# Sixteen-head attention on one core: the outputs of each head group leave for DRAM, and numerators and softmax sums come back in the layout in which they are divided

## The chip, the cores and the metric

The program runs on one core of a Trainium2 chip. Its time is the device time of one execution in microseconds (us): the median of three runs, beside one execution that was profiled. The core's engines work side by side, each through its own instructions in order: PE (TensorE: matrix products, and transposes through an identity matrix), DVE (VectorE), ACT (ScalarE), POOL (GpSimd) and SP (SyncE), which here only issues DMAs. They wait for one another on semaphores. PE writes into banks of PSUM, DVE and ACT read them.

## The reference, cut to what matters

Input x is [8, 512, 256] (8 rows of 512 tokens, width 256), and the context too. Four blocks follow one another:

```python
x = x + L0_xattn(layernorm(x), ctx)          # attention-free mixing with a position bias
x = x + L0_ffn(layernorm(x))                 # 8 experts, each takes the 512 best tokens
x = x + L1_xattn(layernorm(x), ctx, mask)    # 16 heads of 16, causal mask       <- touched
x = L1_ffn(x):
    x = x + layernorm(attention(x))          # 16 heads of 16, with biases        <- touched
    x = x + layernorm(moe(x))                # 8 experts, each token takes 2
```

The two touched parts compute, for each of the 8 rows,

```python
logits  = q @ k.T * scale                    # per head, 512 x 512
weights = exp(logits - max)                  # L1_xattn: masked first, sum kept above 1e-9
out     = (weights @ v) / weights.sum(-1)    # numerators / sums, 512 x 16 for each head
y       = concat_heads(out) @ Wo
```

Everything that the change moves lies between `weights @ v` and `@ Wo`.

## The kernel before, in words

The function `attention` handles 16 batches one after the other: batches 0 to 7 are the 8 rows of the cross-attention ("context" batches), batches 8 to 15 the 8 rows of the self-attention ("self" batches). A batch is 64 steps, in 4 head groups of 16 steps (4 heads by 4 chunks of 128 queries). A step on PE is one product that only serves the maximum of each query's logits (L2223, banks pm, read by DVE), which runs ahead of the scores, and one product for the scores (L2240, bank ps), which ACT turns into exponentials (L2400). In a context batch the mask enters the scores by a PE product (L2244) or by an ACT copy ahead of it (L2403). Every fourth step four more products multiply weights and values (L2258, bank po). The values carry a column of ones, so po holds for each of a group's 4 heads 16 rows of numerators and one row of sums, 32 rows a head, with the 512 queries along a row. The operands of logits are stacked in three bf16 terms (qstack, kstack); rows 96 to 98 of qstack hold the negated maxima.

What has to be done for the batch besides ("jobs") is put between the steps. `job_table` is a table of (step, bank, name): PE does the job after that step, in bank "a" (emptied by ACT) or "d" (emptied by DVE). Names ending in "+" are for the next batch (turning and projecting its x to q, k, v), in "-" for the batch before. The jobs near the change are:

- `neg1` to `neg3`, at steps 7, 23, 39: PE turns the negated maxima of the group that comes next, DVE copies them to negT, and an SP DMA puts them into qstack ahead of step 16, 32, 48.
- `out0` to `out3`: as soon as ACT has saved po into outT (`save_group`, L2365), PE turns outT with four transposes of 128x128 (L2196), so that queries lie on partitions; DVE takes the reciprocal of the sums and multiplies it onto the numerators (L2627), into the tile att. They stand at steps 20, 36 and 52; out3 is done at step 4 of the following batch.
- `att0-`, `att1-`: att is turned back with four transposes each (L2146) and copied to attT by ACT (L2356), at steps 7 and 9 of the following batch.
- `y0-`, `y1-`: attT times Wo, two pieces each of four products (L2160), at steps 42 and 46 of a context batch, 24 and 27 where the next batch is a self batch, 11 and 14 in the last. DVE adds the result to x (L2641) or to yn.

SP issues all DMAs of this stretch in program order, and what stands behind a waiting issue waits too. In a context batch it issues the next batch's keys (L2041, 8 DMAs from DRAM), neg1, its values and x (L2047, L2030), the first half of its stacked queries (`fill`, L2068, 6 copies of 128 KB from SBUF to SBUF, needed at step 32, where PE begins on the maxima of the next batch), neg2, neg3, the second half and the next batch's first negated maxima. In a self batch a fill is 12 copies, since the keys are stacked in the same way, and the results of the row before are stored (`store_rows`, L2078, `store_prob`, L2084).

The lines quoted stand in the listing:

Of the kernel before, what the change touches and what calls it, by code (L numbers as in the profile page):

```python
# [1802 lines left out]
def job_table(prev_self, next_self):  # L1803

    jobs = [(7, "d", "neg1"), (23, "d", "neg2"), (39, "d", "neg3"),
            (20, "d", "out0"), (36, "d", "out1"), (52, "d", "out2")]
# [74 lines left out]
BEHIND = {"a": ["att0-", "att1-", "u0-", "u1-"], "d": ["out3-", "y0-", "y1-", "logits-"]}  # L1881
# [60 lines left out]
def attention(nc, G, a, opening, head):  # L1942
# [4 lines left out]
    with ExitStack() as ctx:  # L1947
# [14 lines left out]
        outT, rec = st.sb("outT", [P, S]), st.sb("rec", [P, CB, HG])  # L1962
        att, attT = st.sb("att", [P, CB, D]), st.sb("attT", [P, DC, S])
# [19 lines left out]
                 "xn_kept", "spread", "folded", "laid", "prob_ready", "prob_stored", "flagged", "counted", "listed", "summed", "padded"]  # L1983
# [31 lines left out]
        def laid_before(of, i):  # L2015

            whole = of.number * (PER // 2) if not of.self_ else B * (PER // 2)
            return whole + sum(laid(of, k) for k in range(i))

# [3 lines left out]
        with nc.Block() as block:  # L2023

            @block.sync
            def _(sp):
# [68 lines left out]

                def batch(w, par):
                    if w.next_self is False:
# [4 lines left out]
                    negatives(par, 1, w.index("d", "neg1"))  # L2102
                    if w.next_self is False:
# [39 lines left out]
            def _(pe):  # L2143
# [20 lines left out]
                def job(of, bank, name, index, piece=None):  # L2164
# [28 lines left out]
                    elif kind == "out":  # L2193
                        pe.wait_ge(s["o_saved"], past(of.number * NG + i + 1))
                        for t in range(CB):
                            ins = pe.transpose(pj["d"][:, t * P:(t + 1) * P], outT[:, t * P:(t + 1) * P], G["ident"][:])  # L2196
                    elif kind == "att":
                        ins = turn_chunk("a", att, i)
# [73 lines left out]
                def batch(w, par):  # L2272
                    pe.wait_ge(s["free_a"], past(w.base("a")))
                    for g in range(NG):
                        for n in range(ROUND):
# [12 lines left out]
                            for bank, name, piece in w.at(g * ROUND + n):  # L2288
                                if piece == 0 and name in ("att0-", "y0-"):

# [644 lines left out]
```

## Time and profile before

| | us |
|---|---|
| median of three runs | 2318.39 |
| lowest, highest | 2315.61, 2322.12 |
| the profiled execution: its own time | 2319.74 |
| its span in the trace | 2318.0 |
| of the span, busy: PE / DVE / ACT / POOL | 2120.5 / 1287.9 / 1126.8 / 739.1 |

The own time and the span differ by 1.7 us that lie around the traced instructions. The attention loop fills 561.8 to 1694.6 us of the span; before it lie the first two blocks, behind it the end of the last row and the expert layer. Where rows of the trace speak of PE, its busy times are those of pipelined products: two rows that overlap are two products in flight, and the distance between starts is what one costs.

### The profile page before, as it was taken

The numbers are of one execution on the slowest core, as the hardware profiler recorded it, in microseconds if no ns is written. First come the engines' busy times: TensorE is split into PE (matmuls) and PEld (weight loads), VectorE is DVE, ScalarE is ACT, GpSimd is POOL, SyncE is SP. The second block draws the span as 40 slices with busy tenths as digits, with TensorE's granted clock in tenths as the row PEclk, the third lists the DMA queues.
The fourth block names the chain that finished last, engine by engine and source line by source line (L and its number), as shares of the span: only waits on it lengthen the run. The fifth ranks groups of instructions, "written<-read, shape, count | busy, mean of one in ns | idle before, by whom it ended". The sixth has DMA issues, their size and how long they took to land. (4 is left out here: it accounts for less than half of the span.)

```text
span 2318.0 us, 32723 instructions
## 1 busy us (share of the span) xinstructions
PE 2120.5 (91%) x10359; PEld 1191.0 (51%) x10359; DVE 1287.9 (56%) x3377; ACT 1126.8 (49%) x2079; POOL 739.1 (32%) x982
## 2 busy tenths in 40 slices
PE   6897899994999999999999999999859999999995
PEld 2474466661333333333334334334338888888884
DVE  5556543312777777777676777777863542112125
ACT  2223311111698888888866666656622222222223
POOL 3210233334112121222234434345223334333342
PEclk9998999996899999999999999999969999999997
DMA  5335444336443332323245344354127666666784
GB/s 179 130 106 193 137 112 111 93 66 111 89 73 71 66 55 49 75 55 39 30 56 65 42 52 55 49 65 53 23 60 209 192 188 185 186 188 204 201 273 125
DMA packets 200375, 249.75 MB, mean 108 GB/s; under 512 B 29664, under 2 KB 178400, under 8 KB 198176
## 3 DMA queue, kind: packets, MB, share of 16 engines
q1 hardware_dynamic: 178624, 217.96, 38.1%
q0 software_dynamic: 20736, 29.15, 7.2%
q10 hardware_dynamic: 864, 0.79, 0.3%
q8 instruction: 75, 1.23, 0.2%
q14 instruction: 76, 0.62, 0.1%
HBM read 162.77 MB, written 46.53 MB: 90 GB/s over the span
## 5 line engine op out<-in xcount | busy, mean ns | idle before, releaser
L2400 ACT ACTIVATE att_prob<-att_ps 128x512 f32<-128x512 f32 x1024 | 585.5, 596 | 251.2 <-PE att_ps L2240 178.1
L2584 DVE CUSTOM_DVE_ANT_0 att_junk<-att_pm,bias 128x512 bf16<-128x512 f32 x512 | 335.2, 685 | 158.7 <-PE att_pm L2223 157.0
L2580 DVE TENSOR_REDUCE att_tops<-att_pm 128x1 f32<-128x512 f32 x512 | 336.1, 682 | 122.9 <-PE att_pm L2223 121.7
L1529 POOL DMA_INDIRECT sum<-exL_ys,exL_put x106 | 177.2, 1672 | 396.4 <-DVE exL_ys L1731 224.5
L2258 PE MATMUL att_po<-att_prob,att_vals 128*32 128x512 f32 x2048 | 274.5, 608 | 1.0 <-ACT att_prob L2400 1.0
L2223 PE MATMUL att_pm<-att_kstack,head_qstack 96*128 96x512 bf16 x512 | 203.7, 400 | 19.4 <-DMA head_qstack<-att_q 16.8
L2240 PE MATMUL att_ps<-att_qstack,att_kstack 99*128 99x512 bf16 x512 | 194.3, 382 | 16.0 <-ACT att_prob L2400 6.2
L2240 PE MATMUL att_ps<-head_qstack,att_kstack 99*128 99x512 bf16 x512 | 196.4, 384 | 8.3 <-ACT att_prob L2400 3.3
L2223 PE MATMUL att_pm<-att_kstack,att_qstack 96*128 96x512 bf16 x512 | 195.5, 382 | 8.0 <-DMA att_qstack<-att_q 5.0
L2425 POOL TENSOR_SCALAR att_neg<-att_tops 128x16 bf16<-128x16 f32 x62 | 16.0, 258 | 542.7 <-DVE att_tops L2584 334.2
L1622 ACT ACTIVATE exL_hid<-exL_ph,head_b 128x256 f32<-128x256 f32 (+1 forms) x160 | 73.1, 457 | 196.0 <-PE exL_ph L1580 195.2
L1622 ACT ACTIVATE exL_hid<-exL_ph,exL_b 128x256 f32<-128x256 f32 (+1 forms) x152 | 70.9, 467 | 189.7 <-PE exL_ph L1580 189.4
L1676 DVE COPY exL_xgT<-exL_pt 128x256 f32<-128x256 f32 (+2 forms) x96 | 40.0, 458 | 211.5 <-PE exL_pt L1568 208.3
L2403 ACT CAST att_ps<-bias 128x512 f32<-128x512 bf16 x256 | 150.9, 589 | 8.3
L1727 DVE TENSOR_TENSOR exL_ys<-exL_po,exL_b 128x256 f32<-128x256 f32 x74 | 31.4, 424 | 193.5 <-PE exL_po L1602 190.3
L1580 PE MATMUL exL_ph<-exL_xgT,head_qstack 128*128 128x256 f32 (+1 forms) x640 | 136.0, 368 | 2.5 <-DVE exL_xgT L1676 1.8
L1580 PE MATMUL exL_ph<-exL_xgT,exL_w 128*128 128x256 f32 (+1 forms) x608 | 134.1, 378 | 3.6 <-ACT exL_hid L1622 3.5
L1602 PE MATMUL exL_po<-exL_w,exL_hid 128*128 128x256 f32 x592 | 132.6, 382 | 3.1 <-ACT exL_hid L1622 2.1
L1602 PE MATMUL exL_po<-head_qstack,exL_hid 128*128 128x256 f32 x592 | 132.8, 382 | 2.9 <-ACT exL_hid L1622 1.9
L2223 PEld LDWEIGHTS att_pm<-att_kstack,head_qstack 96*128 96x128 bf16 x512 | 50.7, 99 | 152.6 <-DVE att_tops L2584 50.6
L1580 PEld LDWEIGHTS exL_ph<-exL_xgT,head_qstack 128*128 128x128 f32 x640 | 111.0, 191 | 25.0 <-ACT exL_hid L1622 4.7
L1580 PEld LDWEIGHTS exL_ph<-exL_xgT,exL_w 128*128 128x128 f32 x608 | 109.1, 191 | 25.8 <-ACT exL_hid L1622 6.6
(433 smaller groups left out, 3406.1 us busy)
## 6 DMA issues: line engine op xcount, KB each, us to landing
head_qstack<-in_L_W SPq DMA_DIRECT2D x40, 1024.0 KB, 5.3
exL_w<-in_L_W SPq DMA_DIRECT2D x38, 1024.0 KB, 5.3
early_w<-in_L_W SPq DMA_DIRECT2D x16, 1024.0 KB, 5.4
att_qstack<-att_q SPq DMA_DIRECT2D x96, 128.0 KB, 5.3
att_kstack<-att_k SPq DMA_DIRECT2D x96, 128.0 KB, 4.5
head_qstack<-att_q SPq DMA_DIRECT2D x90, 128.0 KB, 5.8
att_kstack<-kstack SPq DMA_DIRECT2D x32, 256.0 KB, 4.8
kstack<-early_k SPq DMA_DIRECT2D x24, 256.0 KB, 4.4
```

The source lines that it names most:

```text
L1529: pool.indirect_dma_start(out=sums[0], out_offset=bass.IndirectOffsetOnAxis(ap=put[slot][:, c:c + 1], axis=0), in_=ys[slot][:, c, :], in_o ...
L1580: mm = pe.matmul(ph[f % 2][:, 0:n * P], w1[slot][:, m, f * P:(f + 1) * P], xgT[:, m, 0:n * P], start=m == 0, stop=m == DC - 1)
L1602: mm = pe.matmul(po[c % 2][:], hid[:, f, c * P:(c + 1) * P], w2[slot][:, f, :], start=f == 0, stop=f == FC - 1)
L1622: act.activation(hid[:, f, 0:n * P], ph[f % 2][:, 0:n * P], gelu, bias=b1[slot][:, f:f + 1]).then_inc(hid_ready, 1)
L1676: ins = dve.tensor_copy(xgT[:, m, 0:n * P], pt[m][:, 0:n * P])
L2223: pe.matmul(pm[i % TOPS][:], stack["q"][par][0:KR, h, t * P:(t + 1) * P], stack["k"][par][0:KR, h, :], start=True, stop=True).then_inc(s[" ...
L2240: mm = pe.matmul(ps[i % 2][:], stack["k"][par][0:KR + 3, h, kc * P:(kc + 1) * P], stack["q"][par][0:KR + 3, h, :], start=not there, stop=m ...
L2258: mm = pe.matmul(po[j * 32:j * 32 + 32, :], vals[par][:, kc, h * VW:h * VW + 32], prob[(i + j) % PROBS][:], start=kc == 0, stop=kc == CB - 1)
L2400: act.activation(prob[i % PROBS][:], ps[i % 2][:], ACT.Exp, scale=SCALE).then_inc(s["p_ready"], 1)
L2403: act.copy(ps[i % 2][:], G["bias"][1][:, (n + 2) % ROUND // HG, :]).then_inc(s["laid"], 1)
L2580: ins = dve.tensor_reduce(tops[g % 2][:, j, t:t + 1], pm[i % TOPS][:], AX.X, ALU.max)
L2584: ins = dve.tensor_tensor_reduce(junk[:, i % TOPS, :], pm[i % TOPS][:], G["bias"][0][:, t, :], 1.0, -BIG / 2, ALU.add, ALU.max, tops[g % 2 ...
```

## The change

The transposes of out0 to out3 and att0, att1 go, but for the last batch, which keeps out2, out3 and att1 (nothing follows it beside which a transfer could run). In their place, per batch:

- ACT still saves po into outT, now two tiles in turn, and waits until the tile's store of two groups earlier is done.
- SP stores each group's outT to DRAM (`store_out`, 256 KB, four a batch).
- For each half of the heads (two groups), SP loads the sums into 128x32 (`load_out`, one DMA of 16 KB) and the numerators straight into attT (one DMA of 256 KB). DVE inverts the sums (`invert`, at step 41 for the batch's first half and at step 9 of the following batch for the second). SP stores the reciprocals (16 KB) and loads them back spread over each head's 16 rows into den (256 KB). DVE multiplies attT by den in place (`divide`, 128x512, at step 48 and at step 16 of the following batch).
- y0- and y1- stand at steps 18 and 21 in every batch, behind a PE wait for both divides; neg2 moves from step 23 to 24.
- SP's order in a batch starts with the second half of the batch before; a context batch's key loads now follow it and neg1.

```diff
 def job_table(prev_self, next_self):
-    jobs = [(7, "d", "neg1"), (23, "d", "neg2"), (39, "d", "neg3"),
-            (20, "d", "out0"), (36, "d", "out1"), (52, "d", "out2")]
+    jobs = [(7, "d", "neg1"), (24, "d", "neg2"), (39, "d", "neg3")]
+    if next_self is None:
+        jobs += [(52, "d", "out2")]
...
-        y0, y1 = {None: (11, 14), True: (24, 27), False: (42, 46)}[next_self]
-        jobs += [(4, "d", "out3-"), (7, "a", "att0-"), (9, "a", "att1-"), (y0, "d", "y0-"), (y1, "d", "y1-")]
+        jobs += [(18, "d", "y0-"), (21, "d", "y1-")]
...
+                def store_out(of, g):
+                    m = g // 2
+                    sp.wait_ge(s["o_saved"], past(of.number * NG + g + 1))
...
+                    sp.dma_start(G["outs"][m, g % 2 * HG:(g % 2 + 1) * HG].rearrange("j r s -> (j r) s"), outT[g % 2][:]
+                                 ).then_inc(s["out_stored"], 16)
+                def load_out(of, m, y_read=None):
+                    sp.wait_ge(s["out_stored"], past(16 * (of.number * NG + 2 * m + 2)))
+                    sp.wait_ge(s["rec_stored"], past(16 * halves_before(of, m)))
+                    sp.dma_start(sums[:], G["outs"][m, :, HD, :].rearrange("j (i q) -> j i q", i=P // HC)
+                                 ).then_inc(s["sums_in"], 16)
...
+                    sp.dma_start(attT[:, m, :], G["outs"][m, :, 0:HD, :]).then_inc(s["nums_in"], 16)
+                def store_recs(of, m):
+                    sp.wait_ge(s["rec_ready"], past(halves_before(of, m) + 1))
...
+                    sp.dma_start(G["recs"][m].rearrange("j (i q) -> (j i) q", i=P // HC), sums[:]
+                                 ).then_inc(s["rec_stored"], 16)
+                def load_recs(of, m):
+                    sp.wait_ge(s["rec_stored"], past(16 * (halves_before(of, m) + 1)))
...
+                    sp.dma_start(den[:], G["recs"][m].unsqueeze(1).broadcast_to([HC, HD, S])
+                                 ).then_inc(s["recs_in"], 16)
                 def batch(w, par):
+                    if not w.first:
+                        store_out(w.prev, NG - 1)
+                        load_out(w.prev, 1)
+                    negatives(par, 1, w.index("d", "neg1"))
+                    if not w.first:
+                        store_recs(w.prev, 1)
+                        load_recs(w.prev, 1)
                     if w.next_self is False:
...
                         load_keys(w.next, 1 - par)
-                    negatives(par, 1, w.index("d", "neg1"))
-                    if w.next_self is False:
...
+                    store_out(w.me, 0)
                     if not w.last:
                         fill(w, 1 - par, 0)
                     negatives(par, 2, w.index("d", "neg2"))
+                    store_out(w.me, 1)
+                    load_out(w.me, 0, None if w.first else w.index("d", "y1-"))
                     negatives(par, 3, w.index("d", "neg3"))
+                    store_recs(w.me, 0)
+                    load_recs(w.me, 0)
                     if not w.last:
                         fill(w, 1 - par, 1)
+                        store_out(w.me, 2)
...
+                                if piece == 0 and name == "y0-":
+                                    pe.wait_ge(s["att_ready"], past(halves_before(w.prev, 0) + DC))
...
+                    done = of.number * NG + g
+                    if done >= 2:
+                        act.wait_ge(s["out_stored"], past(16 * (done - 1)))
+                    act.copy(outT[g % 2][:], po[:]).then_inc(s["o_saved"], 1)
...
+                def invert(of, m):
+                    dve.wait_ge(s["sums_in"], past(16 * (halves_before(of, m) + 1)))
...
+                    dve.reciprocal(sums[:], sums[:]).then_inc(s["rec_ready"], 1)
+                def divide(of, m):
...
+                    dve.tensor_tensor(attT[:, m, :], attT[:, m, :], den[:], ALU.mult).then_inc(s["att_ready"], 1)
...
+                            if not w.first and (g, n) == (0, 9):
+                                invert(w.prev, 1)
+                            if not w.first and (g, n) == (1, 0):
+                                divide(w.prev, 1)
+                            if (g, n) == (2, 9):
+                                invert(w.me, 0)
+                            if (g, n) == (3, 0):
+                                divide(w.me, 0)
```

On PE, the early steps of a context batch in the middle (steps 4 to 7; pm are the maxima, ps the scores, po the values). Before:

```order
L2196 MATMUL att_pjd<-ident,att_outT 128x128 x4
L2223 MATMUL att_pm<-att_kstack,att_qstack 128x512
L2240 MATMUL att_ps<-att_qstack,att_kstack 128x512
L2244 MATMUL att_ps<-bias,identb 128x512
L2258 MATMUL att_po<-att_prob,att_vals 32x512 x4
L2223 MATMUL att_pm<-att_kstack,att_qstack 128x512
L2240 MATMUL att_ps<-att_qstack,att_kstack 128x512
L2223 MATMUL att_pm<-att_kstack,att_qstack 128x512
L2240 MATMUL att_ps<-att_qstack,att_kstack 128x512
L2146 MATMUL att_pja<-ident,att_att 128x128 x4
L2192 MATMUL att_pjd<-identb,att_neg 128x128
```

And of the changed kernel:

```order
L2275 MATMUL att_pm<-att_kstack,att_qstack 128x512
L2292 MATMUL att_ps<-att_qstack,att_kstack 128x512
L2296 MATMUL att_ps<-bias,identb 128x512
L2310 MATMUL att_po<-att_prob,att_vals 32x512 x4
L2275 MATMUL att_pm<-att_kstack,att_qstack 128x512
L2292 MATMUL att_ps<-att_qstack,att_kstack 128x512
L2275 MATMUL att_pm<-att_kstack,att_qstack 128x512
L2292 MATMUL att_ps<-att_qstack,att_kstack 128x512
L2243 MATMUL att_pjd<-identb,att_neg 128x128
```

The two groups of four transposes are gone; the turn of the negated maxima stands where it stood.

On SP, the DMAs of a context batch in order. Before, from the keys on:

```order
L2041 DMA att_kstack<-kstack 32x4096 x2
L2041 DMA att_kstack<-kstack 16x4096 x2
L2041 DMA att_kstack<-kstack 32x4096 x2
L2041 DMA att_kstack<-kstack 16x4096 x2
L2073 DMA att_qstack<-att_negT 3x16x128
L2047 DMA att_vals<-values 128x1148
L2030 DMA x<-sum 128x4x256
L2068 DMA head_qstack<-att_q 16x8x512 x6
L2073 DMA att_qstack<-att_negT 3x16x128 x2
L2068 DMA head_qstack<-att_q 16x8x512 x6
```

Of the changed kernel (outs and recs are the new tensors in DRAM):

```order
L2109 DMA outs<-att_outT 128x512
L2116 DMA att_sums<-outs 128x1x32
L2120 DMA att_attT<-outs 128x1x512
L2079 DMA att_qstack<-att_negT 3x16x128
L2126 DMA recs<-att_sums 128x32
L2133 DMA att_den<-recs 128x1x512
L2047 DMA att_kstack<-kstack 32x4096 x2
L2047 DMA att_kstack<-kstack 16x4096 x2
L2047 DMA att_kstack<-kstack 32x4096 x2
L2047 DMA att_kstack<-kstack 16x4096 x2
L2053 DMA att_vals<-values 128x1148
L2036 DMA x<-sum 128x4x256
```

Five new DMAs and neg1 now stand ahead of the keys; the rows between there and the second half of the queries hold the batch's own stores and loads in the same way.

## Rows read from the trace of the kernel before

**Rows 1.** Windows, batches 0, 4, 10, 15: length; engines busy; clock; DMA.
```profile
561.80:656.70 94.90, 84.49 (x350) 24.48 (x350) 69.37 (x227) 58.95 (x104) 16.79 (x26) 0.81 0.41 73
860.80:928.80 68.00, 65.70 (x349) 24.21 (x348) 49.19 (x159) 58.94 (x106) 13.14 (x30) 1.00 0.34 65
1277.10:1348.00 70.90, 68.57 (x365) 28.58 (x364) 53.17 (x109) 44.54 (x83) 30.90 (x44) 1.00 0.43 54
1633.20:1694.60 61.40, 52.79 (x295) 19.99 (x294) 48.96 (x96) 39.36 (x75) 12.42 (x20) 0.94 0.04 10
```
**Rows 2.** Windows, the four quarters of batch 4: PE, PEld, DVE, ACT, POOL busy.
```profile
860.80:878.20 17.40, 16.93 (x96) 6.71 (x96) 14.58 (x50) 16.25 (x30) 2.51 (x8) 1.00 0.65 156
878.20:894.60 16.40, 15.31 (x80) 4.76 (x79) 11.28 (x36) 14.52 (x26) 4.79 (x10) 1.00 0.38 51
894.60:913.70 19.10, 19.10 (x99) 8.54 (x98) 12.08 (x38) 14.73 (x26) 4.80 (x10) 1.00 0.31 43
913.70:928.80 15.10, 14.36 (x78) 4.20 (x76) 11.25 (x36) 13.43 (x24) 1.04 (x5) 1.00 0.00 1
```
**Rows 3.** Instructions of single lines: count, ns min/median/max, first and last start.
```profile
L2196 PE MATMUL att_pjd<-ident,att_outT x256: 270/272/421, 613.0 to 1697.4; 128*128 128x128 f32 x128
L2146 PE MATMUL att_pja<-ident,att_att x128: 270/273/477, 664.4 to 1702.9; 128*128 128x128 f32 x128
L2356 ACT COPY att_attT<-att_pja x32: 579/586/594, 665.1 to 1703.3; 128x512 f32<-128x512 f32 x32
L2641 DVE TENSOR_TENSOR x<-x,att_pjd x16: 681/687/689, 704.6 to 1171.3; 128x512 f32<-128x512 f32 x16
```
**Rows 4.** Timeline of PE: start, length, line, tiles, count, idle before and releaser.
```profile
815.19 0.60 PE L2196 MATMUL att_pjd<-ident,att_outT 128*128 128x128 f32 x4
815.62 0.38 PE L2223 MATMUL att_pm<-att_kstack,att_qstack 96*128 96x512 bf16 x1
...
838.23 1.03 PE L2160 MATMUL att_pjd<-open_wox,att_attT 128*128 128x256 f32 x4
839.09 0.38 PE L2223 MATMUL att_pm<-att_kstack,head_qstack 96*128 96x512 bf16 x1
...
1314.07 0.38 PE L2223 MATMUL att_pm<-att_kstack,att_qstack 96*128 96x512 bf16 x1 [1.39 <-DMA att_qstack<-att_q]
...
1679.39 1.04 PE L2240 MATMUL att_ps<-att_qstack,att_kstack 99*128 99x512 bf16 x2 [4.82 <-DMA att_qstack<-att_negT]
```
**Rows 5.** Timeline of SP's queue: start, time of issue, line, tiles, DMAs.
```profile
580.67 3.59 SPq L2041 DMA_DIRECT2D att_kstack<-kstack  x8
...
792.80 3.59 SPq L2041 DMA_DIRECT2D att_kstack<-kstack  x8
802.21 0.79 SPq L2073 DMA_DIRECT2D att_qstack<-att_negT  x1
...
816.51 3.87 SPq L2068 DMA_DIRECT2D head_qstack<-att_q  x6
...
1326.23 3.85 SPq L2068 DMA_DIRECT2D att_kstack<-att_k  x6
...
1334.02 0.61 SPq L2078 DMA_DIRECT2D rows<-att_yn  x1
```
**Rows 6.** DMA issues by tile: count, size, median us from issue to landing.
```profile
kstack<-early_k SPq DMA_DIRECT2D x1, 256.0 KB, 2.1
...
aft_wk<-in_L_WkT SPq DMA_DIRECT2D x1, 256.0 KB, 2.8
...
rows<-prob SPq DMA_DIRECT2D x1, 16.0 KB, 1.8
...
att_kstack<-kstack SPq DMA_DIRECT2D x32, 256.0 KB, 4.8
...
rows<-att_yn SPq DMA_DIRECT2D x8, 512.0 KB, 8.5
```
**Rows 7.** Timeline of ACT in batch 3, which starts at 792.80.
```profile
795.80 0.58 ACT L2365 COPY att_outT<-att_po 128x512 f32<-128x512 f32 x1
```

More of the change, by code:

```diff
@@ L1880 @@
 BEFORE = {"a": ["turn0+", "turn1+", "q0+", "q1+"], "d": ["neg0+"]}
-BEHIND = {"a": ["att0-", "att1-", "u0-", "u1-"], "d": ["out3-", "y0-", "y1-", "logits-"]}
+BEHIND = {"a": ["att1-", "u0-", "u1-"], "d": ["out3-", "y0-", "y1-", "logits-"]}
 def cuts_of(self_):
@@ L1961, in attention @@
         prob = [st.sb(f"prob{i}", [P, S]) for i in range(PROBS)]
-        outT, rec = st.sb("outT", [P, S]), st.sb("rec", [P, CB, HG])
-        att, attT = st.sb("att", [P, CB, D]), st.sb("attT", [P, DC, S])
+        outT, rec = [st.sb(f"outT{i}", [P, S]) for i in range(2)], st.sb("rec", [P, CB, HG])
+        attT, den, sums = st.sb("attT", [P, DC, S]), st.sb("den", [P, S]), st.sb("sums", [P, HC * S // P])
+        att = den[:].rearrange("p (t d) -> p t d", t=CB)
         junk = st.sb("junk", [P, TOPS, S], BF16)
@@ L2018, in laid_before, with halves_before @@
             return whole + sum(laid(of, k) for k in range(i))
+        def halves_before(of, m):
+            return of.number * DC + m
         def first_batch(batch):
@@ L2288, in batch @@
                             for bank, name, piece in w.at(g * ROUND + n):
-                                if piece == 0 and name in ("att0-", "y0-"):
-                                    bank_, name_ = {"att0-": ("d", "out3-"), "y0-": ("a", "att1-")}[name]
-                                    pe.wait_ge(s["free_" + bank_], past(w.index(bank_, name_) + 1))
+                                if piece == 0 and name == "y0-":
+                                    pe.wait_ge(s["att_ready"], past(halves_before(w.prev, 0) + DC))
                                 if piece == 0 and name == "logits-":
@@ L2318, in behind @@
                     pe.wait_ge(s["free_d"], past(nd + 1))
-                    job(last, "a", "att0-", na)
-                    job(last, "a", "att1-", na + 1)
-                    pe.wait_ge(s["free_a"], past(na + 2))
+                    job(last, "a", "att1-", na)
+                    pe.wait_ge(s["att_ready"], past(halves_before(last, 0) + 1))
+                    pe.wait_ge(s["free_a"], past(na + 1))
                     job(last, "d", "y0-", nd + 1)
@@ L2324, in behind @@
                     list_head()
-                    job(last, "a", "u0-", na + 2)
-                    job(last, "a", "u1-", na + 3)
-                    pe.wait_ge(s["free_a"], past(na + 4))
+                    job(last, "a", "u0-", na + 1)
+                    job(last, "a", "u1-", na + 2)
+                    pe.wait_ge(s["free_a"], past(na + 3))
                     job(last, "d", "logits-", nd + 3)
@@ L2797, in batch @@
                                 dve.wait_ge(s["folded"], past(1))
+                            if not w.first and (g, n) == (0, 9):
[6 more added lines that the diff above has]
+                                divide(w.me, 0)
                             for name in w.done(g * ROUND + n, "d"):
-                                if name == "out0" and not w.first:
-                                    dve.wait_ge(s["job_a"], past(w.index("a", "att1-") + 1))
                                 job(w.of(name), name, w.index("d", name))
```

23 lines of the change are left out of this document (18 added, 5 removed).

## The prediction

> **What bounds the kernel now.** I read the table by stretches first, once by batches and once by the quarters of one batch, then the rows of the turns themselves, then the timelines of PE, SP and ACT at the places where a job meets a wait, and the DMA table last. Through the whole attention loop PE is busy nearly without a break: 65.70 of 68.00 us in a context batch, 68.57 of 70.90 in a self batch, at the full 2.4 GHz; only batch 0 shows a lower mean clock, 0.81 [rows 1]. So an instruction taken off PE is worth its issue time, unless another engine is as late in that stretch. The quarters show where that is: ACT is busy 16.25 of 17.40 us in the first and 13.43 of 15.10 in the last, while the third (19.10 of 19.10) is PE alone [rows 2]. The chain of waits of the page ends in the expert layer and says nothing on this stretch.
>
> **What goes.** Four transposes show 0.27 us each [rows 3], but overlap: the four at 815.19 let the next product start at 815.62, so a turn costs 0.43 us of PE [rows 4]. The trace has 256/4 + 128/4 = 96 turns [rows 3]; the last batch keeps three, so 93 x 0.43 = 40.0 us of PE's time goes, 6 x 0.43 = 2.6 in a middle batch. ACT loses two copies of 0.586 us a batch [rows 3].
>
> **What moves.** y0 and y1 are four pieces. A piece takes 839.09 - 838.23 = 0.86 us [rows 4], 3.44 together, and in a context batch they go from the third quarter to the second.
>
> *Context batches 1 to 6*, by the quarters of [rows 2]. First: three turns out (out3, att0, att1), 17.4 - 1.3 = 16.1; ACT's floor falls with its two copies to 16.25 - 1.17 = 15.1. Second: one turn out, y in, 16.4 - 0.43 + 3.44 = 19.4. Third: one turn and y out, 19.1 - 3.87 = 15.2; ACT needs 14.73 there and the last quarter shows 15.1 where it needs 13.43, so I take 15.5. Fourth: nothing left to move, out2 goes beside a busy ACT, 14.9. Sum 65.9 against 68.0: 2.1 each, 12.6 for six. Ends: 2.6 where every turn counts; 0.9 where only those in the second and third quarter do.
>
> *Batches 7 and 8*, with one foot in each kind: 2.2 each, 4.4 (ends 0.9 and 2.6).
>
> *Self batches 9 to 14.* At step 32 PE already waits 1.39 us for the block copies of the stacked queries, at 1314.07, 37.0 us into the batch [rows 1, 4]. These copies are released by the key projections, with three turns ahead of them (1.3 us), so step 32 comes 1.3 earlier; out0 behind them only lengthens the wait. Out1 and out2 give 0.9, together 2.2. Against it: the second set of copies starts now at 1326.23, 49.1 us into the batch, and the rows' store issued behind it at 1334.02 lands after 8.5 us instead of 2 to 3, so it queues behind them [rows 5, 6]. In the new order the set stands behind the loading of den, which comes behind the inversion at step 41, and the den load and a store share the queue with it. I estimate that the next batch's first negated maxima land 1.1 us late, so 1.1 is left, 6.6 for six (ends 0 and 2.2).
>
> *Batch 0.* Its keys were issued at 580.67, about 20 us ahead of neg1, and now stand behind it and run into the weight loads; the copies for step 32 queue behind all that. I take a loss of 0.9: three turns, 1.3, against some 2.2 us of waiting (ends a loss of 4, nearly the 4.8 us that one queued key load takes [rows 6], and a gain of 1.3).
>
> *Batch 15 and the end of the last row.* PE stands 4.82 us at step 48 for negT, at 1679.39 [rows 4]; without out1 DVE gets to that copy earlier, and one turn and its ACT copy go behind the loop. I take 3.5 (ends 0 and 6).
>
> **What is added.** Per half of the heads a chain: store, sums, inversion, store of reciprocals, den, divide. In a context batch po of the last group is saved 3.58 us in (795.80 + 0.58 - 792.80) [rows 5, 7]. The nearest rows are single transfers: a 256 KB store 2.1, a 256 KB load 2.8, a 16 KB store in short pieces 1.8; where the queue is full, 4.8 [rows 6]. With single prices: 3.6 + 2.1 + 1.8 = 7.5, ahead of the inversion at step 9, which is due at 9/16 x 16.1 = 9.1. Then 0.5 for the inversion (estimate: a 128x512 pass takes 0.687 [rows 3], this is 128x32, with the hand-overs), 1.8 and 2.8, and twice 0.4 us of SP's issue: den is there at 15.0. The divide is due at step 16, 16.1. So it is covered by 1.1 us, by the steps of the next group, and I cost it at nothing. If the cover is gone: DVE stands in the divide, and behind it all maxima of the following steps, which empty pm; with three banks of pm PE goes on for three steps, about 3 us, then waits as long as DVE. PE's own wait for the divide stands at step 18, with every score behind it. The queue is nearly free there, because the 1.5 MB of keys now come behind den. Ends for the chain: single prices, 15.0, and 4.8 for each transfer, 3.6 + 9.6 + 0.5 + 9.6 = 23.3; I take the lower, as no large transfer stands ahead of it in the queue.
>
> By the Trainium skill's page "DMA: Bandwidth & Descriptors" (section "Why a DMA increments its semaphore by 16 and not by 1") a transfer is spread over the largest number of engines, up to 16, that divides the slowest dimension of both sides; numerators, sums and den have 8 heads there, so they would run on 8. The rows cannot show it, since the loads in them have 128 rows on both sides. As an estimate, what 256 KB cost more than 16 KB, 1.0 us, would double and den be there at 16.0, still just in time: it raises the chance of the slower rival and leaves the sum.
>
> DVE's two divides and inversions, some 1.4 + 0.6 us, replace reciprocals and multiplications in four groups; DVE is busy 49.19 of 68.00 [rows 1], so no gain is counted and no loss. ACT's new wait is for a store two groups, over 30 us, back. On SP neg1 is now behind two new issues, ready at 3.6 + 2.1 + 0.9 = 6.6, and was issued at 802.21, 9.4 us in [rows 5]: hidden. The keys move from 0 to about 15 us in, are issued within 3.6 [rows 5] and are needed at step 32, now 35.5. Context copies, issued from 816.51, get 1.7 us more until that step. Neg2, one step later, keeps eight steps.
>
> **Sum.** 12.6 + 4.4 + 6.6 - 0.9 + 3.5 = 26.2 us. The profiled execution took 2319.74, so 2293.5; it lies 1.35 above the median of 2318.39, so 2292. All lower ends give 5.4 + 1.8 + 0 - 4 + 0 = 3.2, 2315; all upper ones 15.6 + 5.2 + 13.2 + 1.3 + 6 = 41.3, 2277.
>
> **Rivals.**
> - *Slower: the divide becomes the bound.* With t for each of the four dependent transfers, den comes at 4.1 + 4t. Up to t = 3.0 it is in time; up to 3.75 the pm banks cover it; beyond that each half costs 4t - 15, twice a batch, and from t = 4.0 that exceeds the gain. Midway between 3.75 and the queued 4.8, at 4.3, a batch loses 4.4 and gains 2.2: over 15 batches +33, 2350. For it: four latencies in a row, twice a batch, and SP's issues in order between them. Against it: single rows of 1.8 to 2.8 [rows 6]. Chance 0.10.
> - *No change: what is late next takes it.* The self batches' copies give back all, ACT bounds the first and fourth quarter of context batches, batch 0 loses 4: the lower ends, 2315. For it: ACT's 16.25 of 17.40, and the wait of 1.39 that exists already [rows 2, 4]. Against it: ACT loses copies in that quarter. Chance 0.10.
> - *Every turn counts in full.* 40.0 us, 2278. For it: PE is above 96% busy in the loop [rows 1]. Against it: step 32 of the self batches waits for copies. Chance 0.10.
>
> **How the numbers follow.** The forecast has 0.70. About 0.3%, 7 us, is what a measurement of this kernel can tell from no change. Faster by more than that, below 2311, holds the forecast and the third rival, 0.80; within it lies the second, 0.10; above it the first, 0.10. The range goes from 2276 to 2313: both ends of the terms, and part of the second rival; outside lie the first, and the rest of the second.
>
> **What would show it.** The context batches at about 65.9 us, their quarters near 16.1, 19.4, 15.5, 14.9; self batches at 69.8 and a wait for copies at step 32 and at step 0; den landing about 15 us into a batch and again about 15 after the save of the second group. DVE idle ahead of the divides, released by a DMA, or PE idle ahead of y0, would show the chain late and make the prediction wrong on the slow side; self batches of 68.7 would make it wrong on the fast side.

## The result, and the profile after

The changed kernel took 2338.44 us (median of 4 runs, 2336.61 to 2343.11), the kernel before beside it 2320.26 (2315.61 to 2322.45): a ratio of 1.0079, with a 95% interval of 1.0065 to 1.0093. It is 18 us slower, where 26 us faster had been forecast, and above the upper end of the range, 2313. The profiled execution has a span of 2336.7 us, 18.7 more than before.

The table by stretches again, now of the changed kernel: batches 0, 4, 10 and 15, to be read against [rows 1] (start:end us, length, then PE, PEld, DVE, ACT, POOL busy, granted clock, DMA share, GB/s):

```profile
567.50:661.40 93.90, 80.39 (x338) 22.51 (x338) 67.80 (x221) 59.26 (x104) 16.74 (x26) 0.84 0.48 89
864.90:932.40 67.50, 63.67 (x325) 21.13 (x324) 47.68 (x153) 58.68 (x104) 13.37 (x30) 1.00 0.46 97
1279.30:1356.10 76.80, 70.44 (x341) 26.80 (x340) 54.56 (x105) 43.80 (x80) 31.09 (x44) 0.93 0.47 78
1655.00:1716.60 61.60, 52.40 (x275) 18.37 (x274) 51.04 (x96) 38.76 (x73) 14.09 (x20) 0.94 0.14 41
```

Context batch 4 is 0.5 us shorter than before, self batch 10 5.9 us longer, and its clock fell from 1.00 to 0.93. Measured from the first exponential of one batch to that of the next (the last batch to the end of its last one), the 16 batches account for the difference so: the six self batches 9 to 14 took 449.3 us instead of 426.4, 22.9 more; context batches 1 to 6 gave 3.9, batches 7 and 8 1.9, batch 0 1.0, batch 15 0.3. The loop is thus 15.8 us longer. The remaining 2.9 lie where no instruction was changed: the loop began at 567.5 instead of 561.8, and the part behind it was 2.8 shorter. In the profiles of the experiments, with the same instructions ahead of the loop, it began at 562.2 to 566.7, so that is scatter.

Where in a self batch? The third and fourth quarter of batch 10, of the kernel before and then of the changed one:

```profile
1314.30:1332.80 18.50, 18.38 (x93) 7.93 (x93) 13.38 (x23) 11.52 (x21) 16.41 (x17) 1.00 0.31 42
1332.80:1348.00 15.20, 15.08 (x93) 6.49 (x93) 11.15 (x23) 10.17 (x21) 3.53 (x6) 1.00 0.69 91
```
```profile
1316.10:1335.70 19.60, 19.48 (x89) 7.61 (x88) 13.40 (x22) 11.62 (x21) 15.24 (x16) 0.91 0.25 56
1335.70:1356.10 20.40, 17.64 (x89) 6.73 (x89) 13.33 (x22) 10.41 (x20) 3.49 (x6) 0.83 0.69 106
```

The last quarter alone lost 5.2 us, the third 1.1, both at a lower clock; the first half gave 0.4. The timelines of SP, POOL, DVE and PE around the beginning of that quarter (step 48, where DVE divides the batch's first half) show how. SP first:

```profile
1329.39 0.37 SPq L2126 DMA_DIRECT2D recs<-att_sums  x1
1331.08 0.61 SPq L2133 DMA_DIRECT2D att_den<-recs  x1
1331.74 3.86 SPq L2074 DMA_DIRECT2D att_kstack<-att_k  x6
1335.65 3.85 SPq L2074 DMA_DIRECT2D att_qstack<-att_q  x6
```
```profile
1337.68 2.34 POOL L2523 TENSOR_TENSOR att_ukept<-open_xn,weight 128x1024 f32<-128x1024 f32 x1
```
```profile
1334.71 1.29 DVE L2633 TENSOR_REDUCE att_tops<-att_pm 128x1 f32<-128x512 f32 x2 [0.84 <-PE att_pm L2275]
1337.75 2.82 DVE L2748 TENSOR_TENSOR att_attT<-att_attT,att_den 128x512 f32<-128x512 f32 x1 [1.75 <-DMA att_den<-recs]
1340.49 3.07 DVE L2633 TENSOR_REDUCE att_tops<-att_pm 128x1 f32<-128x512 f32 x5
```
```profile
1338.12 0.38 PE L2292 MATMUL att_ps<-head_qstack,att_kstack 99*128 99x512 bf16 x1
1341.23 0.61 PE L2275 MATMUL att_pm<-att_kstack,att_qstack 96*128 96x512 bf16 x1 [2.73 <-DVE att_tops L2633]
1341.63 0.63 PE L2292 MATMUL att_ps<-head_qstack,att_kstack 99*128 99x512 bf16 x1
...
1347.02 0.63 PE L2292 MATMUL att_ps<-head_qstack,att_kstack 99*128 99x512 bf16 x1
...
1347.85 0.38 PE L2292 MATMUL att_ps<-head_qstack,att_kstack 99*128 99x512 bf16 x1
```

Four things follow one another. Den is issued at 1331.08 and is there at 1337.7, after 6.7 us; until then DVE stands idle for 1.75. By then POOL has begun a long pass over two tensors in SBUF (1337.68, 2.34 us), and the divide, which takes 0.69 us in the same kernel elsewhere, takes 2.82 and ends half a microsecond after POOL's pass. Behind it stand the maxima; PE has filled its three pm banks and idles 2.73 us. And it comes back at half clock, 1.2 GHz: a product takes 0.63 instead of 0.38 us, and starts 0.43 behind the last one instead of 0.22, until 1347.5. In each of batches 9 to 14 the trace shows an idle time of 2.72 or 2.73 at this place, and in batches 10 to 14 PE comes back from it at half clock; in batch 9 it doesn't.

### The profile page after: what moved, and what is told of

Read it like the earlier page. It is cut to its first block and busy times, and to the rows that moved or that the text cites. A ratio compares the mean times of both kernels' runs of the same rounds, so it can differ in the third digit from the quotient of the medians.

```text
span 2336.7 us, 32215 instructions
## 1 busy us (share of the span) xinstructions
PE 2104.7 (90%) x9987; PEld 1152.7 (49%) x9987; DVE 1283.6 (55%) x3299; ACT 1116.7 (48%) x2048; POOL 744.6 (32%) x982
## 5 line engine op out<-in xcount | busy, mean ns | idle before, releaser
L2292 PE MATMUL att_ps<-att_qstack,att_kstack 99*128 99x512 bf16 x512 | 197.1, 388 | 16.9 <-ACT att_prob L2453 4.7
L2275 PEld LDWEIGHTS att_pm<-att_kstack,att_qstack 96*128 96x128 bf16 x512 | 50.6, 99 | 163.2 <-DVE att_tops L2633 51.3
```

The lines of the kernel that those rows point to most:

```text
L2275: pe.matmul(pm[i % TOPS][:], stack["q"][par][0:KR, h, t * P:(t + 1) * P], stack["k"][par][0:KR, h, :], start=True, stop=True).then_inc(s[" ...
L2292: mm = pe.matmul(ps[i % 2][:], stack["k"][par][0:KR + 3, h, kc * P:(kc + 1) * P], stack["q"][par][0:KR + 3, h, :], start=not there, stop=m ...
```

## The experiments

**The divide moved.** In all but the last batch, the first half is divided eight steps later.

```diff
-                            if (g, n) == (3, 0):
+                            if (g, n) == ((3, 0) if w.last else (3, 8)):
                                 divide(w.me, 0)
```

> The divide of the batch's own first half moves from step 48 to step 56 (in the last batch it stays). Theory A (the divide at step 48 is the cost: DVE stands in it, first for den, which lands 6 to 7 us after its issue beside the block copies, then for POOL's long multiplication that has begun meanwhile; PE runs out of pm banks, idles 2.7 us and comes back at half clock): PE's gap at step 48 falls from 2.7 us to under 0.5, no half-clock stretch follows, self batches 9 to 14 go from 73.5-76.9 us to 70-71, context batches from 67-69 to about 66, the time to about 2303. Rival B (the second set of block copies, issued 2 to 4 us later than before and landing as late, makes the last quarter long): the last quarter of a self batch stays at 18.5 us or more and the time at 2330 or more.

Measured: 2310.72 us (2308.71 to 2313.92; ratio to before 0.9962, 0.9949 to 0.9975). The idle time at step 48 is gone in every batch but the last, where nothing was moved. Context batches 1 to 6 are 66.6 us each, self batches 69.3 to 71.7. So the wait of DVE at step 48 cost some 28 us, more than the whole gain that was forecast. Rival B falls, since the second copies land no earlier than in the changed kernel, 68 to 71 us after the first product of a self batch against 67 to 70, while the last quarter is back at 15. Batches 4, 10 and 14 of this run:

```profile
859.40:926.00 66.60, 63.23 (x319) 21.22 (x324) 47.93 (x153) 58.63 (x105) 13.37 (x30) 1.00 0.50 98
1270.00:1341.20 71.20, 67.51 (x341) 26.25 (x340) 52.43 (x106) 43.39 (x80) 31.10 (x44) 0.98 0.52 84
1555.40:1624.80 69.40, 65.93 (x341) 25.92 (x340) 52.76 (x106) 43.34 (x81) 31.11 (x44) 1.00 0.53 86
```

The time is 8 us above what theory A gave. Batch 10 is 1.8 us longer than batch 14, at a clock of 0.98. Its PE rows show the place, step 32, where the wait of [rows 4] has grown from 1.39 to 2.24 us and now brings half clock with it (0.63):

```profile
1306.55 0.38 PE L2275 MATMUL att_pm<-att_kstack,att_qstack 96*128 96x512 bf16 x1 [2.24 <-DMA att_qstack<-att_q]
...
1308.73 0.63 PE L2275 MATMUL att_pm<-att_kstack,att_qstack 96*128 96x512 bf16 x1
```

**POOL's pass behind the divide.** The divide stays at step 48; POOL's long pass waits for it.

```diff
                     if w.next_self:
+                        pool.wait_ge(s["att_ready"], past(halves_before(w.me, 0) + 1))
                         keep(w.next, 1 - par)
```

> The divide stays at step 48, but POOL's long multiplication (the kept copy for the next batch) waits until that divide is done. Theory A with POOL as a part of the cost: DVE's standstill falls from 3.9 us to the wait for den alone, 1.7 to 2.2, PE's gap to 0.5 to 1 us, no half clock after it; self batches 70 to 71.5, time about 2312; context batches unchanged, as POOL's multiplication isn't run there. If den alone is the cost, the divide ends no earlier and self batches stay at 73.5 to 77. Rival B: no change, 2338.

Measured: 2316.54 us (2309.59 to 2323.07), 22 less than the changed kernel. Self batches 9 to 14 took 69.2 to 73.9 us. All the divides of the changed kernel and of this run (min/median/max ns):

```profile
L2748 DVE TENSOR_TENSOR att_attT<-att_attT,att_den x31: 680/691/2821, 648.4 to 1704.2; 128x512 f32<-128x512 f32 x31
```
```profile
L2749 DVE TENSOR_TENSOR att_attT<-att_attT,att_den x31: 680/689/718, 646.7 to 1678.0; 128x512 f32<-128x512 f32 x31
```

No divide is longer than 0.72 us any more. What is left at step 48 is the wait for den alone, between nothing and 3.8 us, on average 1.5 in batches 9 to 14 instead of 3.9 for both. So with POOL's pass out of the way 22 of the 28 us came back. The Trainium skill states the mechanism on its page "SBUF — State Buffer", section "Who interferes with whom": a DVE instruction with two inputs in SBUF contends with a GpSimd instruction that reads SBUF, and the one that comes second waits until the other is through. The trace agrees, with 2.82 against 0.69 us.

**The copies behind den.** SP waits for den before it issues the second set of copies.

```diff
                     if not w.last:
+                        sp.wait_ge(s["recs_in"], past(16 * (halves_before(w.me, 0) + 1)))
                         fill(w, 1 - par, 1)
```

> SP issues the second set of block copies only when den has landed. If the copies slow den down, den lands 3 to 4 us after its issue instead of 6 to 7, the divide at step 48 waits under 0.5 us in context and self batches, and PE's gap there goes. If den is slow by itself (8 heads, spread from a small tensor), it still takes 6 us or more. The copies land some 3 us later, at 69 to 72 us of a self batch: rival B expects 3 us more in every self batch than the changed kernel has, 2355; theory A expects the loss at step 0 to be smaller than what step 48 gives back, about 2320.

Measured: 2317.22 us (2312.23 to 2326.49). DVE's idle time ahead of all divides, by what ended it, in the changed kernel and here (us, times):

```profile
  DMA att_den<-recs: 29.4, 16
```
```profile
  DMA att_den<-recs: 3.0, 4
```

Without copies behind it, den was in time for step 48 in every batch but 12 and the last, and there it took 3.7 and 4.1 us from its issue. SP shows the same for batches 0 to 14, where its wait for den was over 3.4 to 4.2 us after the issue. In the changed kernel DVE got den 5.2 to 7.0 us after its issue wherever it waited for it beside copies. So the copies slow a transfer that was issued ahead of them. What is behind it doesn't count alike, though: at step 16 of a context batch of the changed kernel eight key loads follow den after 0.7 us, and it was there within 4.7 us in batches 1 to 5 and after 5.35 in batch 6. With den in time the divide was also through before POOL's long pass began (0.69 us at most in batches 9 to 14), so this run takes away both parts of the standstill at once. The copies themselves landed later, PE waited 1.0 to 1.7 us for negated maxima at the next batch's start, and self batches took 70.7 to 75.3 us: both theories had a part.

**No division.** Without sums, inversion, reciprocals, den and divides; y waits for the numerators (taken out of SP, DVE and PE).

> Left out: the division. No sums are loaded, no inversion, no reciprocals stored or loaded, no divide; the numerators are loaded straight into attT and y waits for them alone. The stores, the numerator loads, the moved y jobs and all turns that went stay as in the changed kernel. It shows what the turns are worth without the second round trip: theory A expects the forecast of the first two thirds, context batches near 65.5, self batches near 69.5, about 2290. Rival B (copies late through the stores and loads that remain): self batches above 72, 2315 or more.

Measured: 2303.50 us (2299.61 to 2308.72; ratio 0.9926, 0.9903 to 0.9949). Context batches 66.3 us, self batches 69.2 to 71.1. That lies between the two theories (2290 and 2315). So even with the whole round trip of the reciprocals gone the turns were worth 17 us and not 40, or the forecast 26: the rest isn't lost in that trip. In self batches little was gained, 0.7 us each: PE waits 2.1 to 2.4 us at step 32 in each, and half clock follows in four of six.

**Work put into that wait.** Beside the late divide, the value projections of the next self batch move ahead of step 32. One of them, the same in the kernel before.

```diff
-        jobs += [(15, "a", "k0+"), (18, "a", "q0+"), (31, "a", "k1+"), (34, "a", "q1+"), (40, "a", "v0+"), (43, "a", "v1+")]
+        jobs += [(15, "a", "k0+"), (18, "a", "q0+"), (31, "a", "k1+"), (34, "a", "q1+"), (25, "a", "v0+"), (28, "a", "v1+")]
```

> The late divide, and beside it the two value projections of the next self batch (v0+, v1+) move from steps 40 and 43 to 25 and 28, so that PE has 3.4 us of work before step 32, where it waits 2.0 to 2.3 us for the stacked copies and often comes back at half clock. Theory C (in self batches the turns' time went into that wait, since the copies' chain starts only 0.5 us earlier, and the wait then costs the clock): the wait falls to under 0.3 us, no half clock follows, self batches 9 to 14 go from 69.3-71.7 us with the late divide alone to 67.5-68.5, the time from 2311 to about 2295. Rival D (the copies or ACT bound the whole batch, not step 32 alone): the wait turns up again at step 48 or 0, self batches stay above 69.5 and the time at 2306 or more.

> The kernel before, with one of the two value projections (v0+) moved from step 40 to 29: 1.7 us of PE's work, against its wait of 1.39 us at step 32. Theory C: the wait goes, self batches 9 to 14 fall by 1.2 to 1.4 us each, the time by about 8 us against before, to about 2312. Rival D: no change within 3 us.

Measured: 2309.05 us (2305.15 to 2311.79), only 1.7 less than with the late divide alone; and the kernel before with v0+ at step 29, 2311.94 (2310.59 to 2314.97; ratio 0.9967, 0.9954 to 0.9979), 8.6 less. In the kernel before, theory C holds: no wait, and batch 10 is all PE:

```profile
1275.20:1345.10 69.90, 68.72 (x365) 28.72 (x364) 52.66 (x109) 44.63 (x82) 30.88 (x44) 1.00 0.43 54
```

In the changed kernel the wait at step 32 went too, but self batches stayed at 70.0 to 72.9, as rival D has it. PE now waits 1.1 us for DVE in the third quarter of each, and at the first step of the next batch behind five of the six, as here in batch 10:

```profile
1269.51 0.39 PE L2292 MATMUL att_ps<-head_qstack,att_kstack 99*128 99x512 bf16 x1 [1.45 <-DMA head_qstack<-att_negT]
```

The negated maxima land behind the second set of copies, whose issue began 54.9 us after the first product of batch 9 and whose last copy landed at 71.1.

**Normalisation ahead, and batch 0's keys.** The next x is normalised, turned and first projected one step earlier; then, in batch 0 alone, the keys again ahead of neg1.

```diff
-        jobs += [(11, "a", "turn0+"), (13, "a", "turn1+"), (55, "d", "neg0+")]
+        jobs += [(10, "a", "turn0+"), (12, "a", "turn1+"), (55, "d", "neg0+")]
...
+                    if w.first:
+                        load_keys(w.next, 1 - par)
                     negatives(par, 1, w.index("d", "neg1"))
```

> As the run with both value projections ahead, and the normalisation of the next x, its turns and its first projections one step earlier (statistics at steps 0 to 3, turns at 10 and 12, k0+ at 14, q0+ at 17; q0+ of context batches at 14). PE waits 0.9 us for that normalisation at its first turn in self batches. Theory C: the stacked copies start about 1 us earlier and the rest of the wait at step 32 goes; where none is left, nothing changes: 2288 to 2295 in all. Rival D: up to 1 us per batch less, since the copies land earlier: 2282.

> As the run before it in this call, and in batch 0 alone the next batch's keys are issued ahead of neg1, as in the kernel before. PE waits 2.2 to 2.9 us at step 32 of batch 0 in the kernels with the changed order and 0.6 in the kernel before, with half clock behind it. If the keys are what the copies queue behind, that wait falls to under 1 us and batch 0 from 95.7-98 to about 93: 3 to 4 us less. If it is the weights, no change.

Measured: 2301.96 us (2300.26 to 2306.68), and with the keys 2303.43 (2299.50 to 2308.08), the same in the medians. The first is 7 us less than with the value projections ahead alone, but above both expectations: PE's wait at the start of the batch stayed, at 1.5 to 2.0 us. Context batches became 65.9. Batch 0 is seen in the profiles: 97.6 us without, 90.3 with the keys first. PE's wait at step 32 of batch 0, in the changed kernel and with the keys first:

```profile
628.86 0.38 PE L2275 MATMUL att_pm<-att_kstack,att_qstack 96*128 96x512 bf16 x1 [2.28 <-DMA att_qstack<-att_q]
```
```profile
620.82 0.39 PE L2278 MATMUL att_pm<-att_kstack,att_qstack 96*128 96x512 bf16 x1 [0.57 <-DVE att_tops L2640]
```

The gain in batch 0 is twice what was expected. Seven microseconds there and no difference between medians of 4 and 5 runs: in the second profile self batch 9 was 3.6 us longer, batches 10 to 14 within 1.5, and the part behind the loop 3.1 longer.

**The second copies first.** Now with values, normalisation and keys ahead: the second copies are issued ahead of the reciprocals, den behind neg0+, and the first half is divided at step 4 of the next batch (the numerators of each half get a semaphore of their own for it). Then the same edit in the changed kernel, alone.

```diff
-                    store_recs(w.me, 0)
-                    load_recs(w.me, 0)
                     if not w.last:
                         fill(w, 1 - par, 1)
+                    store_recs(w.me, 0)
...
                         negatives(1 - par, 0, w.index("d", "neg0+"))
+                        load_recs(w.me, 0)
...
+                            if not w.first and (g, n) == (0, 4):
+                                divide(w.prev, 0)
```

> As the run with the keys first (values and normalisation ahead), and the second set of block copies is issued ahead of the reciprocals, den is loaded at the end of the batch behind the first negated maxima, and the first half is divided at step 4 of the following batch (in the last batch as in the changed kernel). Theory E (with the wait at step 32 filled, self batches were bound by the second copies: issued 3 to 4 us later than in the kernel before, behind the reciprocals' round trip, and landing 2 us later still beside den; PE then waits in the first steps of the next batch): copies land at 64 to 66 us into a batch, the wait at a batch's start goes, self batches fall from 70.4-73.3 to 67.5-68.5, the time from 2303 to about 2283. Rival F (the rate of the copies themselves, or PE's own work, holds self batches at 70): 2298 or more.

> The changed kernel with this one edit alone (second copies ahead of the reciprocals, den at the end of the batch, the first half divided at step 4 of the next): values, normalisation and batch 0's keys stay as in the changed kernel. Theory E: the wait at step 48 goes as with the late divide, the wait of 2 us at step 32 and its half clock stay: self batches 69 to 71, time 2305 to 2310, hardly better than the late divide alone, since there step 32 bounds the batch. Rival F: the same as the late divide, 2311.

Measured: 2296.81 us (2289.10 to 2300.86; ratio 0.9897, 0.9878 to 0.9915), and 2319.38 (2308.30 to 2321.43) in the changed kernel alone. The second misses what was expected by 10: its self batches are 71.3 to 71.8, with the wait at step 32 as before it, half clock behind that in all six of batches 9 to 14, and, in batches 10 to 14, a new wait of 0.7 us for DVE behind the divide at step 4, ahead of the one of 0.9 for the normalisation, which the changed kernel has too. Its batch 0 took 99.1 us in that profile. In the first, the copies land 66 to 67 us into the batch and the wait at the batch's start is gone, as theory E has it, but self batches 10 to 14 stay at 70.1, the length that rival F gave, though for another reason, as the next runs show; the time lies between the two. The quarters of its batch 10:

```profile
1259.50:1275.90 16.40, 15.08 (x78) 4.74 (x78) 14.99 (x37) 11.22 (x21) 3.11 (x8) 1.00 0.17 52
1275.90:1297.90 22.00, 21.87 (x105) 10.47 (x104) 13.40 (x24) 11.83 (x21) 8.32 (x13) 1.00 0.67 85
1297.90:1314.80 16.90, 15.09 (x72) 4.24 (x70) 14.65 (x27) 10.50 (x19) 14.78 (x18) 1.00 0.27 60
1314.80:1329.60 14.80, 14.64 (x89) 6.09 (x89) 10.61 (x21) 10.11 (x20) 5.25 (x7) 1.00 1.03 150
```

In the first and third quarter DVE is busy 14.99 of 16.40 and 14.65 of 16.90 us, and PE waits for it, 2.6 us in the batch, of which 1.1 at one place in the third quarter (us in total, times, longest):

```profile
PE att_pm L2281 <- DVE att_tops L2639: 2.6, 6, 1.1
```

**Less of DVE there, and its passes elsewhere.** First three of four normalising passes are left out, and only batch lengths are compared. Then all four are run, four steps earlier, and their statistics three.

```diff
-                                at, spread, scaled = g * ROUND + n, 25 if w.last else 29, 33 if w.last else 36
+                                at, spread, scaled = g * ROUND + n, 25 if w.last else 26, 33 if w.last else 32
```

> As the run with the second copies first (values, normalisation and keys ahead too), and left out: three of the four passes by which VectorE normalises the attention output of the row before, at steps 36 to 38 of a self batch (each takes 1.2 to 1.4 us beside GpSimd's work). What stands behind the loop may change with the values, so batch lengths are compared, not the time. If VectorE bounds the third quarter of a self batch (14.65 busy of 16.90 us, PE waits for it), that quarter falls to 15.0 to 15.8 and PE's wait of 1.1 us in it goes; self batches from 70.1 to 68.3-69. If PE or the copies bound it, the batches stay at 70.

> As the run with the second copies first, complete again, and VectorE normalises the row before at steps 32 to 35 instead of 36 to 39 (its statistics at 26 to 29 instead of 29 to 32; the last batch as it was), ahead of GpSimd's splitting of keys and queries. In the kernel before these passes take 0.4, 0.4, 0.6 and 1.4 us, in the run with the copies first 0.6, 1.2, 1.3 and 1.4, since the value projections moved ahead bring them beside GpSimd's two-input passes. If that collision is what lengthens the third quarter, the passes take 0.4 to 0.6 us each, the quarter falls from 16.9 to 15.0-15.8, self batches 9 to 14 from 70.1 to 68-69, the time from 2297 to about 2286. If DVE is late there by its own work, or the order of the passes only moves the wait: 69.5 or more, and 2294 or more.

Measured: with the passes left out (one run) self batches fell from 70.1 to 68.1 us, and the third quarter of batch 10 from 16.90 to 14.90. With all of them, earlier: 2280.30 us (2278.15 to 2281.58; ratio 0.9826, 0.9812 to 0.9839), self batches 10 to 14 67.4 to 67.6 us. The third quarter of batch 10 is 15.0. That is 41 us faster than the kernel before. The passes in the kernel before, with the copies first, and now (min/median/max ns):

```profile
L2671 DVE TENSOR_SCALAR att_yn<-att_yn,att_ymv,att_yrstd x32: 397/408/1391, 1248.3 to 1716.8; 128x256 f32<-128x256 f32 x32
```
```profile
L2730 DVE TENSOR_SCALAR att_yn<-att_yn,att_ymv,att_yrstd x32: 406/1221/1389, 1232.8 to 1693.0; 128x256 f32<-128x256 f32 x32
```
```profile
L2730 DVE TENSOR_SCALAR att_yn<-att_yn,att_ymv,att_yrstd x32: 400/411/781, 1223.2 to 1676.1; 128x256 f32<-128x256 f32 x32
```

Most passes took three times as long beside POOL's splitting of keys and queries, and 0.4 us ahead of it. So DVE bounded that quarter by the collision, not by its own work. The collision came in large part with the value projections: in the changed kernel the four passes of batch 10 take 0.41, 0.77, 0.71 and 1.39 us, from the run with the projections ahead on 0.6, 1.2, 1.3 and 1.4.

## Why the prediction was wrong, point by point

- *What goes off PE.* 372 products fewer, as counted. That they are worth their issue time where PE bounds was right: the last version's self batches are 2.4 to 2.6 us below the 70.0 of the kernel before with its wait filled, and six turns of 0.43 make 2.6. The two kernels differ in more than the turns, so this is agreement and not a test.
- *Context batches, 65.9.* The mechanism was right, the size off: 66.6 to 69.1 in the changed kernel, 66.6 once the divide had moved. Of the quarters (16.9, 18.8, 16.0, 14.9 there, against 16.1, 19.4, 15.5, 14.9) the first was mis-sized most: three turns gave 0.5 us and not 1.3. ACT is busy 15.59 of its 16.90 us in the changed kernel; that it is what holds the quarter was not tried. The missing 0.7 us came back, to 65.9, when the next x was normalised, turned and first projected one step earlier; the forecast had left the place of these jobs out.

```profile
864.90:881.80 16.90, 16.08 (x85) 5.38 (x85) 14.34 (x50) 15.59 (x28) 2.59 (x8) 1.00 0.32 86
```

- *The chain of transfers.* The step that failed: the chain was costed at nothing, for both halves, and its lateness at step 48 cost some 28 us. The first divide, at step 16, was covered as worked out, in all the middle batches but one (0.6 us): den was issued 11.8 us into context batch 4 and DVE, due there at 16.5, didn't wait. The second was put down as the same, "as no large transfer stands ahead of it in the queue". None did; twelve copies stood behind it, and with them den took 6.7 us in batch 10 and not 2.8. Even alone it took more than the 2.8 of a plain load of that size: in the last batch, where no copies run, DVE waited for it at both divides, and it was there 3.7 and 4.3 us after its issue (1665.19 to 1668.86, 1699.90 to 1704.23):

```profile
1668.86 0.69 DVE L2748 TENSOR_TENSOR att_attT<-att_attT,att_den 128x512 f32<-128x512 f32 x1 [0.88 <-DMA att_den<-recs]
1704.23 0.69 DVE L2748 TENSOR_TENSOR att_attT<-att_attT,att_den 128x512 f32<-128x512 f32 x1 [1.58 <-DMA att_den<-recs]
```

  The rule weighed there, on the page "DMA: Bandwidth & Descriptors" of the Trainium skill (section "Why a DMA increments its semaphore by 16 and not by 1"), gave 3.8 as an estimate; the trace comes nearer to it than to the row. That the number of engines is the reason was not tried. The two kinds of stores were priced well: 2.0 for those of 256 KB against 2.1, 1.7 for the reciprocals of batch 10 (1329.39 to 1331.07) against 1.8.
- *The slower rival* had the right mechanism, three pm banks and then PE as late as DVE, at one of its two places, and had been given a chance of 0.10. Its price left out two things: that the divide, with both inputs in SBUF, waited for POOL's pass (2.82 us), and that PE came back from the idle time at half clock. The forecast had named DVE's load as harmless by its busy share, which says nothing of what a single instruction meets.
- *Self batches, 69.8.* Without the divide's wait they took 69.3 to 71.7. The first term was mis-sized: three turns less ahead of the key projections were to bring step 32 forward by 1.3 us, and the copies started 0.5 earlier, since PE now waited 0.9 for the normalised x at its first turn. The rest went into the wait for the copies at step 32 (1.39 to 2.2), which the forecast had for out0 alone, and that wait at times cost the clock another 1.8. The copies' lateness at the next batch's start was forecast at 1.1; with the late divide it showed up once (1.32 us, behind batch 12), and in most batches only when step 32 was cleared.
- *Batch 0, a loss of 0.9.* A gain of 1.0 in the changed kernel's profile, losses of 0.8 to 4.2 in the seven others with that order (94.9 us before). The reason given, the keys behind neg1, was right: the four profiles with the keys first have 90.3 to 91.1. The batch scatters by itself, too: with its instructions and order as before it took 91.9 in the run of the kernel before with v0+ moved.
- *Batch 15 and the end, 3.5.* 0.3 in the batch; the idle time of 4.82 at step 48 became 4.65. Without out1 DVE did begin what stands ahead of that copy, its ranking passes for the expert layer, 3.5 us earlier in the batch. But three of the four passes with two inputs, and not two, then ran beside POOL's passes (1686.01 to 1695.26) and took 3.0 us instead of 0.96. So the copy came only 1.6 us earlier in the batch, and PE stood before it 1.3 us earlier. The same pass before and after:

```profile
1673.88 0.96 DVE L2695 TENSOR_TENSOR att_qf<-att_qf,lower 128x768 f32<-128x768 f32 x1
```
```profile
1690.03 3.00 DVE L2761 TENSOR_TENSOR att_qf<-att_qf,lower 128x768 f32<-128x768 f32 x1
```

  With three passes of the normalisation left out these four took 0.96 each and the wait was gone; no run changed them alone. Behind the loop 620 to 625 us were seen over all runs, too much scatter for the half microsecond expected.

## What to carry to other kernels

A transfer that stands on a path is priced with what is issued behind it, not only with what is ahead: with copies behind it den took some 3 us longer, with the eight key loads behind, it came too late in one batch of six. When work is taken off the busiest engine, follow the waits that it hid: here PE's time went into three waits one after another (step 48, step 32, the batch's start) and then into a collision between DVE and POOL, and only when all were cleared was it worth about what its instructions cost. A DVE pass that is moved is checked against what POOL does at that moment.

## What the runs showed of the hardware that was not expected

- Copies issued later slowed an earlier transfer on the same queue: den took 6.7 to 7.0 us with twelve copies of 128 KB issued right behind it (batches 9 to 14 of the changed kernel), 3.4 to 4.3 without.
- A DVE pass with two inputs in SBUF took 2.82 us instead of 0.69 beside a POOL pass, others with two inputs 3.0 instead of 0.96, and passes of 0.40 took 1.2 to 1.4 beside POOL's two-input passes.
- After idle times of 2.0 to 2.7 us PE came back at half clock in many cases and not in others: at step 32 in batch 10 of the late divide, after 2.24 us, and not in its batch 14, after 2.02; in the changed kernel not after 2.73 us in batch 9. The granted clock of the stretch around that idle time in batch 10 of the changed kernel was down to 0.64:

```profile
1338.50:1347.60 9.10, 6.37 (x22) 2.19 (x22) 6.08 (x8) 3.06 (x6) 1.52 (x1) 0.64 1.13 179
```
